# Two layers of cross attention and experts on eight cores: folds in row tiles, a first norm without the constants table, and dummy matmuls between the stages

### What is the reference?

```python
# x, ctx: (64 batches, 64 tokens, 128)
def layer0_attention(ctx, z):            # 16 heads of 64
    x, lat = layer_norm(ctx, g_m, b_m), layer_norm(z, g_l, b_l)
    q = lat @ Wq
    k, v = split(concat([x, lat], axis=1) @ Wkv)
    return softmax(q k^T * 64 ** -0.5) v @ Wout
x = x + layer0_attention(ctx, layernorm(x))
x = x + experts_choose(layernorm(x))     # 8 experts, each takes its top tokens, 128 -> 256 -> 128
x = x + layer1_attention(layernorm(x), ctx, ctx, group_prob, mask)   # 16 heads of 8
x = x + mixture(layernorm(x))            # 16 experts of 64, top 2 by token, and a shared one
```

### Which lines change?

The folds are made of four matmuls of 64 rows and 128 columns, the two heads of a pair on the two row halves and in two banks, and the zero blocks in the lower half of the rows' second block are no longer all loaded. The first norm takes its two constants from memsets, not from the table `cols`, and GpSimd applies two of four batches. ScalarE does a first Exp on one column at the start. The items of a slot become steps of their own. The weights' transposes and `sel` in the mixture are padded to 128 rows; `sel` is loaded four times. All lists are new, and the dummies can use any bank.

```diff
-COLS = (..., "var_mul", "var_add", "sq0", ...)
+COLS = (..., "sq0", ...)
+    G.parts = [G.sb(f"mx{half}_weight_parts", [P, HT, P // E1, E1]) for half in range(2)]
-    G.place("sel", [2 * E1, E1 * F1], F32, 1, stack)
+    G.place("sel", [P, E1 * F1], F32, 1, stack)
...
-    SLOTS, PARTS = NC0 + 4, 5
+    SLOTS, PARTS = NC0 + 4, 7
...
-        def fold(r):
-            G.wait(pe, "wqk", r)
-            for k in range(2):
-                pair = 2 * r + k
-                mm = pe.matmul(bank[r][:, k * 256:(k + 1) * 256], G["wqk"][:, pair, 0, :],
-                               G["wqk"][:, pair, 1:3].rearrange("p e d -> p (e d)"), start=True, stop=True)
-            mm.then_inc(self.s_fold, 1)
-        fold(0)
-        fold(1)
-        self.transpose_kv(pe, 0)
-        fold(2)
-        fold(3)
-        for item in self.items[:4]:
-            self.tensor_item(pe, item)
+        if k in (1, 2, 9, 10):
+            self.fold(pe, k - 1 if k < 3 else k - 7)
+        if k in (3, 4):
+            self.transpose_kv(pe, k - 3)
+        if 5 <= k < 9:
+            self.tensor_item(pe, self.items[k - 5])
+
+    def fold(self, pe, r):
+        G = self.G
+        pe.wait_ge(G.loaded["wqk"][r], 32)
+        if r >= 2:
+            pe.wait_ge(self.s_al, 2 * r - 2)
+        for k in range(2):
+            for e in range(2):
+                rows = slice(e * DH0, (e + 1) * DH0)
+                mm = pe.matmul(G.bank[2 * (r % 2) + e][:, k * D:(k + 1) * D], G["wqk"][rows, 2 * r + k, 0, :],
+                               G["wqk"][rows, 2 * r + k, 1 + e, :], start=True, stop=True)
+        mm.then_inc(self.s_fold, 1)
...
+        if k == 0:
+            act.wait_ge(self.s_half, 1)
+            act.activation(self.table[:], G.mhalf[:, 0:1], ACT.Exp)
...
+            for kind, (mul, add) in enumerate(((1.0, EPS), (1 + EPS, EPS * EPS))):
+                rows = slice(kind * S, (kind + 1) * S)
+                dve.memset(self.var[rows, 0:1], mul).then_inc(self.s_var, 1)
+                dve.memset(self.var[rows, 1:2], add).then_inc(self.s_var, 1)
...
-        for b in range(half * HB, (half + 1) * HB):
+        for b in range(half * HB, half * HB + 2):
             dve.tensor_scalar(kv[:, b, :], kv[:, b, :], self.mv[:, b, 0:1], self.rstd[:, b:b + 1], ALU.subtract,
                               ALU.mult).then_inc(self.s_ln, 1)
...
-        G.wait(pool, "cols")
...
-            pool.tensor_scalar(self.ve[:, part], self.mv[:, part, 1], G.col("var_mul"), G.col("var_add"), ALU.mult,
+            pool.tensor_scalar(self.ve[:, part], self.mv[:, part, 1], self.var[:, 0:1], self.var[:, 1:2], ALU.mult,
                                ALU.add).then_inc(self.s_rs, 1)
...
+        if k in (3, 4):
+            half = k - 3
+            pool.wait_ge(self.s_rs, 2 * half + 2)
+            for b in range(half * HB + 2, (half + 1) * HB):
+                pool.tensor_scalar(G["kv"][:, b, :], G["kv"][:, b, :], self.mv[:, b, 0:1], self.rstd[:, b:b + 1],
+                                   ALU.subtract, ALU.mult).then_inc(self.s_lnp, 1)
...
-                mm = pe.transpose(small[0:2 * E1, t * P:(t + 1) * P], self.parts[:, t].rearrange("p k e -> p (k e)"), ident)
+                mm = pe.transpose(small[:, t * P:(t + 1) * P], self.parts[:, t].rearrange("p k e -> p (k e)"), ident)
...
     "tensor": (
-        "pc:-1:0 pc:5 pc:1 pc:6 pc:11 pc:10 pc:16 pc:12 pc:15 pc:21 pc:18 pc:20 pc:17 pc:22 pc:25 pc:23 pc:26 "
+        "st:0 idle0:5 st:1 idle2:2 st:3 st:2 st:9 st:5:8 st:10 pc:0 pc:7 pc:1 pc:5 pc:12 pc:8 st:4 pc:19:20 "
...
-        "pc:77:78 ec0:17:18 pc:83 pc:82 pc:79 pc:88 pc:87 ec0:20 pc:93 pc:99 as0:0 as0:2 awake:2:3 ec1:2 as0:4 "
-        "ec1:4 as0:9 awake:3 ec1:8 awake:6 as0:14 ao0:0 as0:19 ec1:10 ao0:2 ao0:4 ec1:12 ao0:8 awake:1 ao0:6 "
-        "ec1:14:16 ao0:12 ao0:10 ec1:17 ao0:14 ec1:18 ao0:16 ec1:20 awake:10 awake:3 mx0:0 as1:0 mx0:2 as1:2 "
...
+        "pc:129 idle0:2 pc:137 idle0:2 as0:0 idle0:2 as0:2 idle0:6 ec1:2 as0:4 ec1:4 as0:9 idle7:3 ec1:8 idle7:7 "
+        "ao0:0 as0:14 ec1:10 idle7:1 ao0:2 ec1:12 as0:19 ec1:14:18 ao0:4 idle5:1 ec1:20 ao0:8 ao0:6 idle5:7 "
+        "ao0:10 idle5:3 as1:0 ao0:12 as1:2 ao0:14 idle0:2 as1:4 ao0:16 as1:9 idle0:6 ao1:0 as1:14 mx0:0 ao1:4 "
+        "as1:19 mx0:2 ao1:2 mg0:0 mg0:3 ao1:8 idle3:7 ao1:6 ao1:12 mx0:9 mg0:6 ao1:10 mg0:9 mx0:11 ao1:14 mg0:12 "
...
-        G.load(sp, "wqk", r, slice(2 * r, 2 * r + 2))
+        for e in range(2):
+            part = (slice(e * DH0, (e + 1) * DH0), slice(2 * r, 2 * r + 2), slice(0, 2 + e))
+            sp.dma_start(G["wqk"][part], G.A["wqk"][part]).then_inc(G.loaded["wqk"][r], 16)
...
+    for i in range(P // (2 * E1)):
+        sp.dma_start(G["sel"][2 * E1 * i:2 * E1 * (i + 1)], G.A["sel"]).then_inc(G.loaded["sel"][0], 16)
```

More of the change, by code:

```diff
@@ L37 @@
 WARM = 9
[L40 removed]
+COLS = ("g_m", "b_m", "g_l", "b_l", "bq", "bk", "sq0", "sq1", "jj0", "jj1", "big",
         *(f"pair{i}" for i in range(2 * NJ)))
@@ L192, in place @@
         self.ve, self.rstd = sb("ln_vareps", [P, NB]), sb("ln_rstd", [P, NB])
+        self.var, self.table = sb("var", [P, 2]), sb("table", [P, 1])
         self.kvT = sb("kvT", [P, NB, P])
@@ L211, in __init__ @@
         self.s_zero = sem("s_zero")
-        self.s_half = sem("s_half")
-        self.s_ln = sem("s_ln")
+        self.s_half, self.s_var = sem("s_half"), sem("s_var")
+        self.s_ln, self.s_lnp = sem("s_ln"), sem("s_lnp")
         self.s_rs = sem("s_rs")
@@ L220, in __init__ @@
         self.s_wvh, self.s_wvl = sem("s_wvh"), sem("s_wvl")
-        self.s_qv = sem("s_qv")
-        self.s_qv_act, self.s_qv_dve = sem("s_qv_act"), sem("s_qv_dve")
+        self.s_q, self.s_v = sem("s_q"), sem("s_v")
+        self.s_q_act, self.s_q_dve, self.s_vc = sem("s_q_act"), sem("s_q_dve"), sem("s_vc")
         self.s_s, self.s_mx = sem("s_s"), sem("s_mx")
@@ L246, in slot_items, with slot_item @@
         return [("v", c, 0)] + [("q", *item) for item in q.get(c, [])]
+    @classmethod
+    def slot_item(cls, c, part):
+        at = {1: 0, 5: 1, 6: 2}.get(part)
+        items = cls.slot_items(c) if c < NC0 and at is not None else []
+        return items[at] if at is not None and at < len(items) else None
     @staticmethod
@@ L268, in copied, with done @@
     def copied(self, item):
+        if item[0] == "v":
+            return self.s_vc, item[1] + 1
         mine = self.copied_by_act(item)
-        n = sum(self.copied_by_act(x) == mine for x in self.items[:self.items.index(item) + 1])
-        return (self.s_qv_act if mine else self.s_qv_dve), n
+        n = sum(x[0] == "q" and self.copied_by_act(x) == mine for x in self.items[:self.items.index(item) + 1])
+        return (self.s_q_act if mine else self.s_q_dve), n
+    @staticmethod
+    def done(item):
+        return item[1] + 1 if item[0] == "v" else 8 * item[1] + item[2] + 1
     def item_before(self, item):
@@ L307, in tensor_item @@
             if a == 0 and i % 2 == 0:
-                pe.wait_ge(self.s_ah, i // 2 + 1)
-                pe.wait_ge(self.s_al, i // 2 + 1)
+                pe.wait_ge(self.s_ah, i + 2)
+                pe.wait_ge(self.s_al, i + 2)
             if i == 0:
@@ L327, in tensor_item, with tensor_start @@
                 mm = pe.matmul(bank[:], x[:, b, :], w[:, cols], start=(n == 0), stop=(n == 2))
-        mm.then_inc(self.s_qv, 1)
-    def tensor_start(self, pe):
+        mm.then_inc(self.s_v if kind == "v" else self.s_q, 1)
+    def tensor_start(self, pe, k):
         G, bank = self.G, self.G.bank
-        pe.wait_ge(self.s_zero, 1)
-        for _ in range(WARM):
-            pe.matmul(bank[6][:], G.zero[:, 0:P], G.zero[:], start=True, stop=True)
-        def fold(r):
-            G.wait(pe, "wqk", r)
-            for k in range(2):
-                pair = 2 * r + k
-                mm = pe.matmul(bank[r][:, k * 256:(k + 1) * 256], G["wqk"][:, pair, 0, :],
-                               G["wqk"][:, pair, 1:3].rearrange("p e d -> p (e d)"), start=True, stop=True)
-            mm.then_inc(self.s_fold, 1)
-        fold(0)
-        fold(1)
-        self.transpose_kv(pe, 0)
-        fold(2)
-        fold(3)
-        for item in self.items[:4]:
-            self.tensor_item(pe, item)
+        if k == 0:
+            pe.wait_ge(self.s_zero, 1)
+            for _ in range(WARM):
+                pe.matmul(bank[6][:], G.zero[:, 0:P], G.zero[:], start=True, stop=True)
+        if k in (1, 2, 9, 10):
[4 more added lines that the diff above has]
+            self.tensor_item(pe, self.items[k - 5])
@@ L352, in transpose_kv @@
     def transpose_kv(self, pe, half):
         G = self.G
-        pe.wait_ge(self.s_ln, (12, 24)[half])
         if half == 0:
             G.wait(pe, "cols")
+        else:
+            pe.wait_ge(self.s_kvc, 2)
         for k in range(HB):
+            if k < 2:
+                pe.wait_ge(self.s_ln, (9, 19)[half] + k)
+            else:
+                pe.wait_ge(self.s_lnp, 2 * half + k - 1)
```

(144 more changed lines are left out.)

5 lines of the change are left out of this document (3 added, 2 removed), and 59 rows, old and new, of the table ORDER.

### Where does the old version spend its time?

The page is one execution under the profiler, slowest core; times in us unless marked ns, Lnnn a source line. Parts: engine busy times, 40 slices in busy tenths (PEclk is TensorE's granted clock), DMA queues, the critical chain, the costliest instruction groups (busy, mean ns, idle before and its releaser), DMA issues.

```text
span 172.5 us, 4467 instructions; the slowest of 8 cores (169.2 to 172.5 us)
## 1 busy us (share of the span) xinstructions
PE 156.3 (91%) x1358; PEld 125.7 (73%) x1358; DVE 99.4 (58%) x300; ACT 95.6 (55%) x336; POOL 47.1 (27%) x67
## 2 busy tenths in 40 slices
PE   5579799999999999999997699999899898999993
PEld 2268679999898989879896344697476466879882
DVE  1244699554783468773124458744717876666572
ACT  0056346839738642847761356876189996137400
POOL 0020442444343853213244302309720100200000
PEclk9956999999999999999999999999999999999999
DMA  5899970000000000000000292000000000000001
GB/s 110 193 338 343 348 264 0 2 4 0 4 0 0 6 4 0 4 0 4 0 4 0 63 311 74 0 0 4 0 0 6 2 0 0 4 2 0 0 4 61
DMA packets 3670, 9.30 MB, mean 54 GB/s; under 512 B 672, under 2 KB 1312, under 8 KB 3392
## 3 DMA queue, kind: packets, MB, share of 16 engines
q1 hardware_dynamic: 3648, 9.02, 16.9%
HBM read 8.76 MB, written 0.26 MB: 52 GB/s over the span
## 4 chain that ended last, share of the span: by engine, by line
PE 72%; DVE 11%; issue 7%; DMA 4%; POOL 2%; ACT 1%; SPq 1%; DVEq 1%; POOLq 0%; ACTq 0%
PE bank L1290 8%; PE bank L377 7%; PE bank L316 6%; PE bank L327 6%; PE bank L1359 5%; PE bank L406 5%; PE bank L841 4%; DMA wqk<-in_wqk 4%; PE bank L393 4%; PE bank L340 3%; PE bank L421 3%; PE bank L1406 2%; PE bank L860 2%; PE bank L1146 2%; PE bank L1042 2%
## 5 line engine op out<-in xcount | busy, mean ns | idle before, releaser
L625 POOL TENSOR_TENSOR pc_probs<-pc_exp,pc_exp_rsum 128x512 f32<-128x512 f32 x16 | 16.6, 1040 | 36.7 <-DVE pc_exp_rsum L567 36.7
L464 ACT ACTIVATE pc_exp<-bank,pc_neg_max 128x128 f32<-128x128 f32 x64 | 22.6, 374 | 4.5 <-DVE pc_neg_max L560 4.4
L377 PE MATMUL bank<-pc_kvT,pc_q 128*128 128x128 f32 x128 | 17.3, 280 | 1.2 <-DVE pc_q L498 1.2
L1068 ACT ACTIVATE at_exp<-bank,at_neg_max 128x64 f32<-128x64 f32 x64 | 16.5, 347 | 1.8 <-DVE at_neg_max L1080 1.4
L377 PEld LDWEIGHTS bank<-pc_kvT,pc_q 128*128 128x128 f32 x128 | 15.7, 191 | 2.3 <-issue 1.8
L560 DVE TENSOR_REDUCE pc_neg_max<-bank 128x4 f32<-128x512 f32 x16 | 11.0, 687 | 9.6 <-PE bank L377 9.1
L479 ACT ACTIVATE pc_probsT<-bank 128x512 f32<-128x512 f32 x16 | 9.6, 601 | 7.9 <-PE bank L393 7.9
L464 ACT ACTIVATION_READ_ACCUMULATOR pc_exp<-bank,pc_neg_max 128x1 f32 x64 | 13.7, 214 | 0.0
L498 DVE COPY pc_v<-bank 128x512 f32<-128x512 f32 x16 | 10.9, 680 | 4.8 <-PE bank L327 4.8
L1300 ACT ACTIVATE mg_silu<-bank 128x256 f32<-128x256 f32 x18 | 6.7, 379 | 11.1 <-PE bank L1290 8.4
L406 PE MATMUL bank<-pc_probsT,pc_v 128*64 128x64 f32 x256 | 10.9, 227 | 0.3 <-issue 0.2
(11 more groups left out here) (181 smaller groups left out, 398.7 us busy)
## 6 DMA issues: line engine op xcount, KB each, us to landing
w<-in_w SPq DMA_DIRECT2D x2, 1024.0 KB, 12.4
wqk<-in_wqk SPq DMA_DIRECT2D x4, 384.0 KB, 7.2
wg<-in_wg SPq DMA_DIRECT2D x1, 576.0 KB, 6.0
wu<-in_wu SPq DMA_DIRECT2D x1, 576.0 KB, 7.7
wd<-in_wd SPq DMA_DIRECT2D x1, 576.0 KB, 9.4
kv<-in_kv SPq DMA_DIRECT2D x2, 256.0 KB, 6.0
wv<-in_wv SPq DMA_DIRECT2D x1, 512.0 KB, 9.3
wout<-in_wout SPq DMA_DIRECT2D x1, 512.0 KB, 9.9
```

Source lines behind the costliest of these rows:

```text
L377: mm = pe.matmul(bank[c % 2][:, k * P:(k + 1) * P], self.q[:, b, h:h + 2, :], self.kvT[:, b, :], start=True, stop=True)
L464: e = act.activation(self.ex[i][:, k, :], bank[i][:, k * P:(k + 1) * P], ACT.Exp, bias=self.nmax[i][:, k:k + 1], scale=-1.0, accum_out=sel ...
L625: pool.tensor_tensor(self.pn[n % 2][:], self.ex[n % 2][:], self.rz[n % 2][:].unsqueeze(2).to_broadcast((P, 4, P)), ALU.mult).then_inc(self ...
L1068: e = act.activation(self.ex[i][:, j, :], bank[i][:, j * S:(j + 1) * S], ACT.Exp, bias=self.nmax[i][:, j:j + 1], scale=-1.0, accum_out=Non ...
```

### How long did it take before?

| | |
|---|---|
| median of 3 runs | 173.81 us (173.67 to 173.86) |
| the profiled execution | 174.01 us, slowest core's span 172.5 us |
| TensorE busy | 156.3 us (91%) |
| VectorE busy | 99.4 us (58%) |
| ScalarE busy | 95.6 us (55%) |
| GpSimd busy | 47.1 us (27%) |
| granted TensorE clock, slowest core | 0.980 |
| cores' spans | 169.2 to 172.5 us |

### Faster or slower?

Run time went down by 2.7%.

The changed kernel takes 169.19 us (median, the lowest run 168.27 us), the kernel before 173.84 us in the same session: ratio 0.973, 95% interval 0.968 to 0.979, that is 4.6 us faster. Now and then an execution of either kernel falls into a slower state (one of the changed kernel took 183.42 us, with two cores at a granted clock of 0.83), and every ratio here leaves such runs out. The profiled execution is its quickest, 168.27 us with 166.7 us of span on the slowest core. Before, the cores' spans lay between 169.2 and 172.5 us; now they lie between 165.9 and 166.7.

The account below looks back on a forecast made before the run. Where the change acts first, the prediction took the kernel to be bound by a chain, not by work. It summed 173.8 - 2.7 (start) - 0.5 (step lists) = 170.6 us, range 167.6 to 174.3.

Parts of the forecast that it names:

- The start, forecast at 3.2 us with 2.7 us left: Kernel start: the table leaves the first power, so query products start 3.2 us earlier; 2.7 us remain after new waits.
- The transposes were expected at 8.3 us: Start: with statistics, power and split apply over when the table lands, transposes move from 11.39 to about 8.3 us.
- The way from there to the query products was forecast at 3.7 us: Start, transposes to query products: copies, high and low parts take the present 3.9 us or a little less.
- the query products, expected at 12.0 us: Start: the first query product could start near 12.0 us instead of 15.30.
- The start's dummies "may keep the clock at 1.00": Start: dummies before the folds may keep the granted clock at 1.00, where the eight fold records had 0.55.
- The folds side by side: Start: half the columns per record and two row halves side by side help keep folds from delaying query products.
- An earlier start passes through the busy stretch whole: From 28 to 90 us TensorE is busy 61.51 of 62.00 us, so an earlier start carries through, less 0.5 us.
- The 0.5 us of new waits: Taken off the start's gain: some 0.5 us of new waits for weights and the second half of the tokens.
- "Behind 110 us the clock is 1.00: dummies have no clock to win there": Behind 110 us TensorE is busy 56.19 of 63.00 us at clock 1.00, so dummies win no clock.
- 18 more dummies as a possible cost of 4.4 us: Behind layer 0's attention: 49 dummies instead of 31 add 4.4 us; most fall into gaps, some push real products.
- The lists' gain of 0.5 us: Step lists: better interleaving of the two halves, set against products pushed by dummies, gains 0.5 us.
- The strongest counter-case, 175.0 us with all dummies on the path: New lists put dummies and early halves ahead of ready products; 4.4 us eats the start's gain: 175.0 us; slower 0.16.

### Why was the prediction right, and where its steps were not?

The forecast was 170.6 us; 169.19 us were measured, against 173.84 us before. The direction held and the time lay in the range, but the gain was taken for 3.2 us and is 4.6 us: one step was wrong, the share of the step lists was taken too small, and in the start two terms were off and partly cancelled.

**The main cause.** Two terms make up the gain. The first norm had waited for a constants table that is sent behind the first weights, so that the power started at 6.4 to 8.6 us before and starts at 5.5 to 6.4 now; with that one wait put back into the changed kernel it took 172.02 us (ratio to the kernel before 0.990 instead of 0.973), so the wait is worth 2.9 us. And the new step lists behind layer 0 let the second half of layer 1's attention end sooner; with the old lists put back there alone it took 170.98 us (0.982), so they are worth some 1.6 us by the times, whose intervals just overlap, and 2.0 us by the traces: from the start of layer 1 to the end it is 76.5 to 76.7 us on every core before, 74.4 to 74.9 after, and 76.3 to 76.7 again with the old lists.

**The start, forecast at 3.2 us with 2.7 us left: right in size, in part by luck.** The first scores begin 3.3 us earlier on the slowest cores, 2.5 us in the mean of all. The transposes were expected at 8.3 us, when the table lands; they begin between 7.91 and 8.47 us on seven cores, at 9.71 us on core 0, where the first fold, which stands ahead of them in the list, waited for its weights until 8.62 us. No core shows a wait for the table in front of them: they follow the first fold and two dummies. The way from there to the query products was forecast at 3.7 us, from the 3.9 us before; but those 3.9 us ended with folds at a clock of 0.55, and the way now takes 2.6 us on core 0 and 2.9 to 3.5 us elsewhere. So the query products, expected at 12.0 us, begin between 11.19 and 12.32: on core 0 a start 1.4 us late met a way 1.1 us short. What the forecast did not see is how the table worked on the time. With the wait back, cores that kept their clock lost 1.6 us, and the others up to 3.8 us (scores at 19.39 instead of 15.64 us on core 7), where TensorE's longer idle time was followed by a granted clock of 0.50. A wait in front of TensorE was paid twice.

**The start's dummies "may keep the clock at 1.00": right.** Without the seven of them the kernel took 170.25 us, 1.0 us more by ratios whose intervals overlap; the scores began at 16.95 to 18.69 us instead of 15.45 to 16.58, and query products of 256 columns started every 0.21 us instead of 0.12. The Trainium skill says in "TensorE: Matmul & The Clock Gate", section "Part 1: The HAM clock gate", that the array runs at 1.2 GHz by default and that activity releases the throttle; the rows agree: on core 0 eight records of a fold took 1.23 us instead of 0.71, and the query products kept the lower rate until 17 us.

**The folds side by side: not needed.** The forecast counted half the columns and two row halves at once among what keeps folds out of the way. With 128 rows again, eight records took 1.05 us instead of 0.71 and the kernel 169.28 us with a ratio of 0.970: nothing measurable. In the changed kernel's trace TensorE still waits 0.37 to 0.86 us for the weights of the third fold on seven cores, so shorter records have little to win; what the fourth fold's place behind the query products brings was not tried. The Trainium skill gives row tiling of matrices of up to 64 rows a speedup of up to 2x in "TensorEngine Tiling (Array Packing)", section "Theoretical Speedup"; here it was 1.05 / 0.71 = 1.5x to 1.13 / 0.71 = 1.6x on the folds.

**An earlier start passes through the busy stretch whole: right.** From the first scores to the start of layer 1 it was 75.9 us before and 75.7 after on the slowest cores. The 0.5 us of new waits that the forecast took off there did not show.

**"Behind 110 us the clock is 1.00: dummies have no clock to win there": wrong.** The old lists had 17 dummies behind 110 us too, so that 1.00 was read with dummies in place; what the old lists do without them was not tried. In the changed kernel, without the 26 of the new lists behind 110 us the granted clock fell to between 0.50 and 0.54 on five of eight cores, and those took some 1.4 us longer from layer 1 to the end, while the two that kept it took 0.5 us less; the median came out the same (169.91 us, 0.973, interval 0.966 to 0.981). Without all 49 behind layer 0 the kernel took 172.43 us (0.992), 3.3 us slower. The forecast priced 18 more dummies as a possible cost of 4.4 us; the 26 behind 110 us cost near 0.5 us where the clock stays, and without all 49 the new lists are slower.

**The lists' gain of 0.5 us: mis-sized.** It measures 1.6 us by the times and 2.0 us by the traces. The forecast read the idle time of TensorE behind 110 us, 6.8 us, and took the order of the halves for a small matter. The traces show its size: the second half's residual of layer 1 came 52.6 us after layer 0 before and 50.2 us after, and the 22 us behind it did not change. The lists bring the second half of expert choice forward (23.2 us after layer 0, was 26.5) and let the first half of layer 1's attention end 7 us later (32.4, was 25.3). That this order is what ends the second half sooner is read from the trace; no single step of the lists was moved alone.

**The strongest counter-case, 175.0 us with all dummies on the path:** it did not come: taking the 49 dummies away made the kernel slower and not faster, so most of their time lies in waits.

What stays open: whether fold 3's new place, the early table load of ScalarE and the split of the slot's items bring anything alone was not tried. With the table's wait back the scores began at 17.11 to 19.39 us, against 16.69 to 19.86 before, so together they bring little without the earlier norm.

### What carries over to other kernels?

Look in the start for a small table that many steps need and that lands behind the big weights; constants that are two numbers can be written by a memset. A granted clock of 1.00 in a stretch that already holds dummies doesn't say that dummies there are useless: look first whether the present ones hold it. Of two interleaved halves, try first the order that ends the later half sooner, even if the other then ends 7 us later, as here.

### What did the hardware show that was not expected?

- The same idle time took the clock on one core and not on another: 2.64 of 5 us busy was followed by 0.50 on core 5, 2.48 of 5 by 1.00 on core 4, in one execution. The metric is the slowest of eight cores, so what can happen to one core nearly always counts. The start before shows the same spread: the fastest core had 1.00 through 8 to 20 us and scores at 16.69 us, the slowest 0.55 from 12 to 16 us and scores at 19.86. Of these 3.2 us, 1.5 stand already at the transposes (9.93 and 11.39 us), 1.2 of them from the table (the power starts at 6.95 and 8.18 us); the rest comes behind them.
- In the start the granted clock of the profile can't be taken alone: without the start's dummies core 0 shows 1.00 from 12 to 16 us, and its products of 256 columns start every 0.21 us, as on core 1, where the record shows 0.50 (1.2 GHz). The distance between starts is the surer reading there.
- GpSimd took 1.64 us to apply the norm to two tiles of 128x128, VectorE 0.66 us. Shared evenly, GpSimd's half released the last transpose on seven cores (0.26 to 0.48 us idle on TensorE).
